# A twelve-sublayer decoder on eight cores: TensorE's idle products at the sublayer ends taken out

## The chip, the cores and the metric

The kernel runs on the eight cores of one Trainium2 chip. Each core works on its own two of the 16 sequences, with no exchange between cores. The metric is the device time in microseconds of the slowest core. Each core has TensorE (PE), VectorE (DVE), ScalarE (ACT), GpSimd (POOL) and SyncE (SP), which issues the DMAs.

## The reference

Input x is 16 sequences of 128 tokens with 256 features, and a context of the same shape. Four layers of three sublayers each add to x what they compute of its layer norm:

```
x = x + L0_attn(norm(x))         lightning attention, 16 heads of 128, blocks of 32
x = x + L0_xattn(norm(x), ctx)   channel attention, 16 heads of 8
x = x + L0_ffn(norm(x))          8 experts, top 2, and shared experts
x = x + L1_attn(norm(x))         power attention, 16 query heads, 8 key heads
x = x + L1_xattn(norm(x), ctx)   rotary attention over the context, 16 heads
x = x + L1_ffn(norm(x))          wide MLP with low-rank experts
x = x + L2_attn(norm(x))         sliding window attention with sinks, 32 heads
x = x + L2_xattn(norm(x), ctx)   attention to the context, one head
x = x + L2_ffn(norm(x))          one of 8 low-rank experts
x = x + L3_attn(norm(x))         causal attention of rank 32
x = x + L3_xattn(norm(x), ctx)   attention over columns
x = x + L3_ffn(norm(x))          16 experts, top 6, and shared experts
```

The norm is (x - mean) / sqrt(variance + 1e-5) over the features. The idle products write to a part of a PSUM bank that nothing reads, so they take no part in any result.

## The kernel before

Each sublayer is a function that registers one program for each engine (sync, gpsimd, tensor, scalar, vector). The function `program` puts them behind each other: the twelve sublayers form three parts, L0a to L0f, L1a to L1f, and L2a to L3f (`PARTS = (0, 3, 6)`). In a part every engine runs its programs in the order of the sublayers, and an engine goes into sublayer k after `wait_ge(core.sublayer_done, k)`. Between parts the semaphores are cleared and all engines meet in a barrier (L2986 in the profile). Tokens lie on partitions, x stays in SBUF as 128 x 2 x 256, and the weights are loaded ahead by SP.

The border between two sublayers runs as follows. The last real products of a sublayer go into a PSUM bank; VectorE adds them to x (`x_step`), takes the statistics (`begin_norm`, L212 to L216, or `begin_norms`, L231 to L242), GpSimd raises to the power -1/2 (`invert_deviation`, L251), VectorE writes the normalised x for each of the two sequences (L267), TensorE transposes it (L285), and ScalarE copies it out (L292 or L294). In expert sublayers the router's products follow (L332, L334, L338), and then the experts'. L1x begins with transposes of the context (L1746). L3x has no transposes and starts with its own products (L2678).

TensorE's own program has products whose result is never read. `keep_clock` (L189) multiplies the identity by itself, in full fp32, `count` times, into columns 256 to 383 of a bank; all such products stand under line L192. It is called in these places:
- at the end of sublayer k, behind its last product, with `STAY[k]` (L2947);
- at the head of the three parts, with `WARM` = 3, ahead of the first transposes (L281);
- in the chosen experts of L2f, twice with 2 (L1362, L1369);
- in `token_attention` (L2x and L3a), with 2 and with 5 (L2533, L2560);
- in `column_cross_attention` (L3x), with 7 (L2681).

They wait for no semaphore of their own and stand in TensorE's queue in program order, so a product behind them starts after them. A matmul of fp32 leaves two records in the profile.

Of the kernel before, what the change touches and what calls it, by code (L numbers as in the profile page):

```python
# [30 lines left out]
LN_EPS = 1e-5  # L31

WARM = 3
STAY = (0, 12, 14, 12, 12, 14, 12, 10, 10, 10, 10, 0)


class Sublayer:
# [151 lines left out]
def keep_clock(core, bank, count):  # L189

    for _ in range(count):
        core.nc.tensor.matmul(bank[:, D:D + P], core.ident, core.ident, start=True, stop=True)  # L192
# [2733 lines left out]
def program(nc, arrays):  # L2926
# [4 lines left out]
    with ExitStack() as ctx:  # L2931
# [4 lines left out]
        def in_turn(eng, name, part):  # L2936
            for k in part:
# [8 lines left out]
                if name == "tensor":  # L2946
                    keep_clock(core, core.bank[1], STAY[k])  # L2947

# [56 lines left out]
```

## Time and profile before

| | us |
|---|---|
| the two timed runs | 610.52 and 658.23 |
| their median | 634.38 |
| the profiled execution | 609.5 |
| span of its slowest core, 3 | 607.4 |
| span of its fastest core, 6 | 601.5 |
| TensorE busy on core 3 | 545.5 (90%) |
| VectorE busy | 375.5 (62%) |
| ScalarE busy | 329.9 (54%) |
| GpSimd busy | 261.3 (43%) |

The span is from the first to the last instruction of a core; the profiled execution's time is 2.1 us longer. Busy times overlap between engines. A TensorE product's duration is from its start until it leaves the array, and the next one starts before that, so durations of a group add up to more than its busy time. "Clock" or PEclk is the granted clock of TensorE as a share of full speed. Idle time of an engine is put down in brackets to what ended it.

### The profile page before, as it was taken

What the parts mean: (1) busy time and instruction counts of PE and PEld (TensorE: products, weight loads), DVE (VectorE), ACT (ScalarE), POOL (GpSimd) and SP (SyncE); (2) the same over time, 40 slices, a digit from 0 to 9 for tenths busy, and PEclk for the clock granted to TensorE, in tenths of its full rate; (3) what the DMA queues carried; (4) which work ended last, traced back from release to release, by engine and by line L of the source; (5) the groups of instructions that cost most, each with busy time, mean ns of one, the idle gap of its engine ahead of it and who ended that gap; (6) DMA issues with size and microseconds to landing.
All of it is one profiled execution on the core that took longest, in us unless ns stands there. A gap on an engine that the chain in (4) does not pass through costs nothing. (4 is left out here: it accounts for less than half of the span.)

```text
span 607.4 us, 11114 instructions; the slowest of 8 cores (601.5 to 607.4 us)
## 1 busy us (share of the span) xinstructions
PE 545.5 (90%) x3980; PEld 467.2 (77%) x3980; DVE 375.5 (62%) x1014; ACT 329.9 (54%) x782; POOL 261.3 (43%) x234
## 2 busy tenths in 40 slices
PE   4999977898799879998889998899888889999997
PEld 3999974554599779995447888887666678789997
DVE  2678766899455546677795663224785445675554
ACT  5877733998666365542457664331244532456563
POOL 2556534011358254411787753323353310135883
PEclk9999997799899999999999999699999999999999
DMA  8990009400091390004200003903100029700000
GB/s 265 309 292 7 2 1 282 152 1 2 28 315 84 107 317 2 3 1 158 87 1 2 0 3 103 297 1 162 64 1 1 2 68 320 254 1 2 2 1 19
DMA packets 4086, 56.43 MB, mean 93 GB/s; under 512 B 576, under 2 KB 832, under 8 KB 1856
## 3 DMA queue, kind: packets, MB, share of 16 engines
q1 hardware_dynamic: 4032, 55.72, 27.4%
q8 instruction: 33, 0.54, 0.4%
q14 instruction: 21, 0.17, 0.1%
HBM read 55.46 MB, written 0.26 MB: 92 GB/s over the span
## 5 line engine op out<-in xcount | busy, mean ns | idle before, releaser
L390 POOL TENSOR_TENSOR exact_parts<-arena,exact_parts 128x768 fp32r<-128x768 f32 x37 | 68.3, 1850 | 30.6 <-PE bank L1205 23.1
L251 POOL TENSOR_TENSOR norm_sb<-norm_sb,half_sb 128x1 f32<-128x1 f32 x24 | 13.8, 582 | 86.9 <-DVE norm_sb L216 45.4
L383 ACT ACTIVATE exact_parts<-arena 128x768 fp32r<-128x768 f32 (+1 forms) x43 | 34.7, 825 | 28.2 <-PE bank L1205 25.8
L192 PE MATMUL bank<-const_sb 128*128 128x128 f32 x300 | 39.6, 288 | 5.9 <-DMA const_sb<-in_const 4.3
L192 PEld LDWEIGHTS bank<-const_sb 128*128 128x128 f32 x300 | 38.5, 204 | 6.8 <-DMA const_sb<-in_const 4.3
L1170 PE MATMUL bank<-exact_parts 128*128 128x256 f32 x156 | 41.9, 289 | 0.0
L1171 PE MATMUL bank<-exact_parts 128*128 128x256 f32 x156 | 41.6, 288 | 0.0
L1271 DVE TENSOR_TENSOR exact_parts<-bank,exact_parts 128x256 fp32r<-128x256 f32 x39 | 16.5, 424 | 31.6 <-ACT exact_parts L1231 31.6
L1176 PE MATMUL bank<-exact_parts 128*128 128x256 f32 x156 | 32.0, 288 | 0.0
L917 ACT ACTIVATE arena<-arena 128x256 f32<-128x256 f32 x64 | 29.2, 507 | 5.0 <-DVE arena L984 5.0
L1171 PEld LDWEIGHTS bank<-exact_parts 128*128 128x128 f32 x156 | 30.6, 196 | 0.0
L1170 PEld LDWEIGHTS bank<-exact_parts 128*128 128x128 f32 x156 | 30.6, 196 | 0.0
L490 PE MATMUL bank<-exact_parts 128*128 128x256 f32 x96 | 26.5, 297 | 4.5 <-ACT exact_parts L589 4.5
L1474 POOL TENSOR_TENSOR exact_parts<-arena,exact_parts 128x768 fp32r<-128x768 f32 x8 | 16.2, 2026 | 27.9 <-ACT exact_parts L1605 27.9
L456 POOL TENSOR_TENSOR exact_parts<-arena,exact_parts 128x512 fp32r<-128x512 f32 x16 | 23.5, 1467 | 9.7 <-ACT exact_parts L589 9.7
L849 PE MATMUL bank<-const_sb,arena 128*128 128x128 f32 x128 | 21.2, 296 | 6.6 <-ACT arena L910 5.5
L984 DVE CUSTOM_DVE_ANT_0 arena<-arena 128x256 f32<-128x256 f32 x64 | 26.8, 456 | 0.0
L491 PE MATMUL bank<-exact_parts 128*128 128x256 f32 x96 | 25.7, 288 | 0.0
L755 POOL TENSOR_TENSOR arena<-ctx_features,arena 128x256 f32<-128x256 f32 x8 | 6.0, 759 | 44.4 <-PE bank L863 44.2
L1176 PEld LDWEIGHTS bank<-exact_parts 128*128 128x128 f32 x156 | 25.0, 197 | 0.0
L642 DVE TENSOR_TENSOR exact_parts<-arena,exact_parts 128x768 fp32r<-128x768 f32 x16 | 22.0, 1372 | 4.9 <-ACT exact_parts L589 4.9
L1951 ACT ACTIVATE arena<-arena 128x256 f32<-128x256 f32 x32 | 19.1, 596 | 10.8 <-DVE arena L2007 10.8
(404 smaller groups left out, 1836.5 us busy)
## 6 DMA issues: line engine op xcount, KB each, us to landing
arena<-in_w_L0a SPq DMA_DIRECT2D x7, 1280.0 KB, 22.8
arena<-in_w_L3late SPq DMA_DIRECT2D x1, 8064.0 KB, 29.6
arena<-in_w_L1a SPq DMA_DIRECT2D x1, 6280.0 KB, 23.1
arena<-in_w_L1x SPq DMA_DIRECT2D x1, 6272.0 KB, 21.9
arena<-in_w_L0f SPq DMA_DIRECT2D x1, 6088.0 KB, 22.8
arena<-in_w_L2a SPq DMA_DIRECT2D x1, 5914.0 KB, 22.4
arena<-in_w_L1f SPq DMA_DIRECT2D x1, 3608.0 KB, 13.6
arena<-in_w_L3f SPq DMA_DIRECT2D x1, 1552.0 KB, 12.3
```

Of the source, the lines that this page charges most:

```text
L192: core.nc.tensor.matmul(bank[:, D:D + P], core.ident, core.ident, start=True, stop=True)
L383: self.nc.scalar.activation(exact(self.high[:, i % self.slots, :]), self.chunk(i), ACT.Copy).then_inc(self.high_done, 1)
L390: on.tensor_tensor(exact(self.low[:, i % self.low_slots, :]), self.chunk(i), self.high[:, i % self.slots, :], ALU.subtract).then_inc(self. ...
L456: nc.gpsimd.tensor_tensor(low(r, part), pairs[:, r, lo:hi], wh[:, r % SLOTS, lo:hi], ALU.subtract).then_inc(wl_vo_done, 1)
L490: nc.tensor.matmul(bank, wide(high(h // 2, part))[:, i, k, :], xh[:, k, :], start=(k == 0), stop=False)
L491: nc.tensor.matmul(bank, wide(high(h // 2, part))[:, i, k, :], xl[:, k, :], start=False, stop=False)
L642: nc.vector.tensor_tensor(low(h // 2, f"qkg{h % 2}"), pairs[:, h // 2, lo:hi], wh[:, h // 2 % SLOTS, lo:hi], ALU.subtract).then_inc(wl_qkg ...
L917: last = nc.scalar.activation(probs[:, u % SM, half * D:(half + 1) * D], sm[:, u % SM, half * D:(half + 1) * D], ACT.Exp, bias=peak_neg[:, ...
L984: last = nc.vector.tensor_tensor_reduce(out=part, in0=part, in1=fill[:, half * D:(half + 1) * D], scale=1.0, scalar=3e38, op0=ALU.add, op1 ...
L1170: nc.tensor.matmul(banks[n], high[:, n * KD + k, :], xh[:, k, :], start=(k == 0), stop=False)
L1171: nc.tensor.matmul(banks[n], high[:, n * KD + k, :], xl[:, k, :], start=False, stop=False)
L1176: last = nc.tensor.matmul(banks[n], low[:, n * KD + k, :], xh[:, k, :], start=False, stop=(k == KD - 1))
```

## The change

The list STAY becomes twelve zeros. Its entries count the idle products at the end of each sublayer; the first and the last are zero in both kernels, so ten ends differ. WARM and the calls inside the sublayers are untouched.

```diff
--- before.py
+++ after.py
@@ -31,7 +31,7 @@
 LN_EPS = 1e-5
 
 WARM = 3
-STAY = (0, 12, 14, 12, 12, 14, 12, 10, 10, 10, 10, 0)
+STAY = (0,) * 12
 
 
 class Sublayer:
```

## Rows read from the trace of the kernel before

**Rows 1.** The page of the profile before, core 3.

```profile
span 607.4 us, 11114 instructions; the slowest of 8 cores (601.5 to 607.4 us)
...
PE 545.5 (90%) x3980; PEld 467.2 (77%) x3980; DVE 375.5 (62%) x1014; ACT 329.9 (54%) x782; POOL 261.3 (43%) x234
...
L192 PE MATMUL bank<-const_sb 128*128 128x128 f32 x300 | 39.6, 288 | 5.9 <-DMA const_sb<-in_const 4.3
```

**Rows 2.** Windows of L192 alone, core 3: from:to, length, busy (count), clock, DMA.

```profile
410.90:415.00 4.10, 3.31 (x29) 3.15 (x29) 1.00 0.00 0
...
495.40:499.40 4.00, 2.64 (x24) 2.45 (x22) 1.00 0.00 0
...
520.40:523.40 3.00, 2.22 (x20) 2.03 (x19) 1.00 1.03 366
```

**Rows 3.** Timeline, head of L0f, core 3: start, length, engine, line, count.

```profile
163.68 4.00 PE L192 MATMUL bank<-const_sb 128*128 128x128 f32 x24
...
166.09 0.41 DVE L267 TENSOR_SCALAR arena<-x_tokens,norm_sb 128x256 f32<-128x256 f32 x1 [0.44 <-POOL norm_sb L251]
...
167.51 0.60 PE L285 MATMUL bank<-const_sb,arena 128*128 128x128 f32 x4
```

**Rows 4.** Timeline, end of L1f and barrier, core 3.

```profile
410.78 3.29 PE L192 MATMUL bank<-const_sb 128*128 128x128 f32 x28
...
412.74 1.05 POOL L251 TENSOR_TENSOR norm_sb<-norm_sb,half_sb 128x1 f32<-128x1 f32 x2 [9.95 <-DVE norm_sb L242]
...
414.86 0.91 PE L192 MATMUL bank<-const_sb 128*128 128x128 f32 x6 [0.79 <-PEq L2986]
```

**Rows 5.** Windows, all engines, L0x, core 3: clock behind POOL's time.

```profile
98.00:100.00 2.00, 0.52 (x2) 0.00 (x0) 1.93 (x3) 0.59 (x1) 1.33 (x2) 1.00 1.14 341
...
102.00:104.00 2.00, 1.88 (x5) 1.49 (x6) 0.67 (x2) 0.60 (x1) 1.79 (x3) 0.50 1.06 365
```

**Rows 6.** Windows, heads of L1f and L2a, core 3.

```profile
372.00:384.00 12.00, 10.96 (x69) 10.58 (x68) 6.84 (x29) 6.00 (x10) 7.01 (x6) 0.74 0.81 257
...
405.00:420.00 15.00, 12.62 (x86) 11.31 (x86) 5.34 (x17) 3.26 (x7) 1.05 (x2) 1.00 0.04 16
```

**Rows 7.** Timeline of TensorE, first L285 of four sublayers, core 0.

```profile
497.23 0.41 PE L285 MATMUL bank<-const_sb,arena 128*128 128x128 f32 x2 [1.32 <-DVE arena L267]
...
506.20 0.41 PE L285 MATMUL bank<-const_sb,arena 128*128 128x128 f32 x2 [0.17 <-DVE arena L267]
...
521.75 0.84 PE L285 MATMUL bank<-const_sb,arena 128*128 128x128 f32 x4 [0.79 <-DVE arena L267]
...
540.45 0.41 PE L285 MATMUL bank<-const_sb,arena 128*128 128x128 f32 x2
```

**Rows 8.** Timeline of TensorE, first L285 of four sublayers, core 1.

```profile
497.87 0.41 PE L285 MATMUL bank<-const_sb,arena 128*128 128x128 f32 x2 [1.32 <-DVE arena L267]
...
507.43 0.41 PE L285 MATMUL bank<-const_sb,arena 128*128 128x128 f32 x2 [0.17 <-DVE arena L267]
...
521.91 0.83 PE L285 MATMUL bank<-const_sb,arena 128*128 128x128 f32 x4 [0.79 <-DVE arena L267]
...
540.63 0.41 PE L285 MATMUL bank<-const_sb,arena 128*128 128x128 f32 x2
```

**Rows 9.** Windows, head of L2f, core 0.

```profile
505.00:516.00 11.00, 10.11 (x67) 9.20 (x66) 5.86 (x28) 3.45 (x10) 0.88 (x2) 0.84 1.09 364
```

**Rows 10.** Windows, heads of L2x and L3f, core 1.

```profile
496.00:506.00 10.00, 8.00 (x48) 7.01 (x48) 6.70 (x27) 2.30 (x8) 0.79 (x2) 0.83 0.90 305
...
535.00:552.00 17.00, 16.11 (x113) 15.12 (x113) 10.82 (x44) 9.39 (x23) 6.69 (x5) 0.90 0.00 1
```

**Rows 11.** Spans and mean clocks of cores 0 and 1.

```profile
core 0: 604.3 us, clock 0.972
...
core 1: 605.9 us, clock 0.971
```

**Rows 12.** Groups of TensorE by line: L1x's wide products.

```profile
L1864 PE MATMUL bank<-arena,xn_features 128*128 128x512 f32 x48 | 22.2, 594 | 0.5 <-ACT xn_features L294 0.5
```

## The prediction

> **What bounds the kernel.** I read the page first. TensorE is busy 90% of a span of 607.4 us, and one group of its products does no work: L192, `keep_clock`, identity times identity, 300 records and 39.6 us [rows 1]. Each product leaves two records. The list STAY asks for 116 products at ten sublayer ends (12+14+12+12+14+12 and four times 10; its first and last entries were zero already), so 232 of the 300 records go, and 68 stay (18 of WARM at three part heads, 50 in the small attentions and in L2f). The 288 ns of one overlap with the next; 28 records stand in 3.29 us [rows 4], 0.118 us each, so about 27 us of TensorE time is removed, whatever the change's title counts as ends. The question is what it covered.
>
> The windows over single ends come next. At the ends of L1f, L2a and L2f the idle products fill 3.31 of 4.1, 2.64 of 4.0 and 2.22 of 3.0 us between the last real product and the next one, all at full clock [rows 2]. The next sublayer can't start earlier than its norm, a chain over VectorE and GpSimd (x added, statistics, L251, L267). So nearly all that is removed lies in a wait that stays. The price of the edit is therefore in two terms only: where the queue of idle products ended after the norm, and what the clock does in a gap that is now empty.
>
> **Term one, time given back.** At the head of L0f on core 3 the 24 records took 4.00 us from 163.68, longer than 28 take at full clock; the second L267 had started at 166.09 and took 0.41, but the transposes L285 waited until 167.51 [rows 3]. Of four transposes the last two need that second L267. They could start at about 166.6 and start at about 167.8: 1.2 us given back on this core. Where the 24 records run at full clock (24 x 0.118 = 2.8 us) I take 0.3. At the part ends a barrier comes after them: GpSimd's L251 ends at 412.74+1.05=413.79, the idle products at 410.78+3.29=414.07, and the next part's first product starts at 414.86 [rows 4]. The barrier can come 0.3 us sooner, if it waits for nothing else (0 if it does); twice, so 0.6. At the end of L1a the idle products are ahead of the context transposes L1746, whose copy shares ScalarE with the norm's; I take 0.1. At the other six ends the second L267 comes after the idle products: nothing. Sum: 1.9 us back on core 3, 1.0 on a core at full clock.
>
> **Term two, the clock.** Its two levels in the trace are 1.0 and 0.5 (2.4 and 1.2 GHz). Where TensorE has little to do it falls: on core 3 it was busy 0.52 of the 2 us from 98, at 1.00, and from 102 the clock stood at 0.50 [rows 5]. It falls even at some ends that have idle products: between 372 and 384 core 3 has a mean of 0.74, while the head of L2a, 405 to 420, has 1.00 [rows 6]. The cover is thus partial, and I expect that without it the clock falls at every end.
>
> What one fall costs is read by setting core 0 against core 1, which run the same code and fell in different places. First L285 to first L285 [rows 7, 8]:
> - L2x: 506.20-497.23=8.97 us on core 0, 507.43-497.87=9.56 on core 1, which had 0.83 in this stretch [rows 9, 10]. One fall: 0.6 us.
> - L2f: 15.55 on core 0 (clock 0.84), 14.48 on core 1. One fall: 1.1 us.
> - L3f to the end: with the spans 604.3 and 605.9 [rows 11], 63.9 on core 0, 65.3 on core 1 (clock 0.90). One fall: 1.4 us.
>
> Here the Trainium skill (TensorE: Matmul & The Clock Gate, "HAM oscillation") has a rule that speaks against this change: the loss is the time at the lower level times one half. The clock of 0.90 over 17 us is 3.4 us at half, so by that rule 1.7 us. The rows say 1.4, 1.1 and 0.6, since behind a norm TensorE also waits for others. Ten such falls would by the rule be 17 us, and with 1.9 us given back the time 625, an estimate from that page; I go by the rows.
>
> New falls of core 3, at heads that now run at full clock: L1x 1.4 and L2a 1.4 (the price of L3f, as both open with wide products back to back: the 48 of L1864 have 0.5 us of idle in all [rows 12]); L2f 1.1; L3a 0.6 (the same function as L2x) and L3x 0.6; L1a 0.6. For the last three no pair of cores gives a price: their bounds are 0 (all of it under another engine's work) and 1.4, and I take the L2x price as the nearest, because products and waits alternate there too. Sum 5.7.
>
> Falls that core 3 has already: at the heads of L0f, L1f, L2x and L3f, in the last two as core 1 has. An empty gap makes them begin sooner and end later. Bounds are 0 and one more fall at 1.4 each. I take 1.0 at L0f, whose clock is back up by its experts today, 0.5 at L1f, 0.3 at L2x and L3f: 2.1.
>
> Net on core 3: 5.7+2.1-1.9=5.9 us. The time is that of the slowest of eight, and the others start 1.5 to 3.1 us below it (cores 1 and 0 [rows 11]) but have more to lose, since core 0 did not fall at L0f, L2x or L3f: about 8.4 for it, 612.7 against 613.3 of span for core 3. For the slowest of eight such draws I add 1.0.
>
> The profiled execution took 609.5 us around its span of 607.4. The sum is 609.5+5.9+1.0=616.4; I say 616. The median of the two runs shown, 634.38, is no execution's time but the middle between 610.52 and 658.23; the profiled one belongs to the first, and so does my number.
>
> SP, ScalarE and the DMA queue issue nothing else and nothing is moved past another step. DMAs for later sublayers hang on `sublayer_done`, so they start later by as much as TensorE does, and no row here has TensorE waiting for weights.
>
> **Rivals.**
> 1. *The idle products don't hold the clock; not slower.* For: with them the clock still fell in four of ten heads on core 3, one of them with no gap at all between the idle products and L285. Against: core 3 passed six heads at full clock, and with TensorE sparse it fell each time. If so, only term one is left: 609.5-1.9=607.6, perhaps 610 with a fall or two more. It decides where the clock would fall anyway.
> 2. *Only the long gaps count.* The two part ends and the end of L2a have gaps of 4.0 us and over, the others mostly 2 to 3. Then new falls are at L1a 0.6, L2a 1.4 and a longer one at L2x 0.3: 2.3-1.9, about 610. The Trainium skill (same page, "Why this matters for your kernels") asks for short idle gaps between bursts, which is this rule; the trace of before has no gap of 2 to 3 us at an end that is empty, so it can't refuse it.
> 3. *The clock doesn't come back in the small attentions; slower by over 2%.* L2x, L3a and L3x have few real products between waits. If low level lasts through each of them, 9 us at the L2x price of 0.6 for 3.4 us is 1.6 each, 4.8 instead of the 1.5 counted, and L2f at three falls adds 2.1: 616.4+3.3+2.1=621.8, and with the upper bounds at L1a and the longer falls about 625. For: these stages are the sparsest. Against: core 1 fell in L2x and was back at full clock in L2f. It decides when the fall at L2x's head outlasts its scores.
> 4. *The edit does nothing* is excluded: the tensor program calls `keep_clock` with these numbers.
>
> **How the numbers follow.** My forecast has 0.62, rival 1 0.12, rival 2 0.10, rival 3 0.16. Two per cent of 610 is 12.2 us, about what a measurement can tell from no change, so the edge is at 622. The forecast with its unknown prices at their lower bounds gives 611, at their upper ones 621 to 623; the rivals add 608 below and 625 above. Range 608 to 625. Slower by over 2%: most of rival 3 and a little of mine, 0.19. Faster by over 2% would need 12 us back where 1.9 are blocked: 0.02. Within 2%: 0.79.
>
> **What would show it.** L192 down to 68 records. At each head, windows with a clock under 1.00 on nearly all cores, and L285 to L285 longer by 0.6 in L2x, 1.1 in L2f, and about 65.3 on every core from L3f to the end. The head of L0f earlier behind L872 by 0.3 to 1.2 us, the barriers by 0.3. If L2a's head stays at 1.00, rival 1 or 2 holds; if L3a and L3x show 0.5 for more than half their time, rival 3. A real product behind a new wait for weights would make all of it wrong.

## The result and the profile after

The changed kernel is slower. The median of its eleven timed executions is 625.1 us, and the ratio to the kernel before on the same chip is 1.0253 (95% interval 1.0219 to 1.0287). I had forecast a loss of 1.1% with the time between 608 and 625: the direction was right, the size less than half of what came, and 625.1 lies just outside the range. Some executions of the kernel before and of the experiments (none of the changed kernel) run with the clock of one die or both down throughout; they are left out of every ratio, and where the profiled execution was such a one, only its undisturbed cores are read.

The page of the profiled execution, core 6, with the lines that answer to [rows 1]:

```profile
span 625.7 us, 10650 instructions; the slowest of 8 cores (614.5 to 625.7 us)
...
PE 540.1 (86%) x3748; PEld 456.8 (73%) x3748; DVE 374.8 (60%) x1014; ACT 329.6 (53%) x782; POOL 261.2 (42%) x234
...
PEclk9999997899889799996999998798988987878999
```

and the group of TensorE by line for the idle products:

```profile
L192 PE MATMUL bank<-const_sb 128*128 128x128 f32 x68 | 12.2, 331 | 12.2 <-PEq L2986 7.4 <-DMA const_sb<-in_const 4.8
```

232 of the 300 records are gone. The page before shows core 3 and this one core 6, so busy times are to be compared on one core: on core 3 L192 fell from 39.6 to 12.5 us, but TensorE as a whole only from 545.5 to 533.0. 27 us of idle products left, and the real ones kept it busy for 13 to 15 us more, depending on how overlaps are counted. The slowest core's span grew by 18.3 us and the mean over the eight by 14.0 (604.7 to 618.7). The slowest, core 6, spent 40.6 us in L1f where the other seven spent 37.2 to 37.5; over twelve executions the mean of the eight is 617.7 and the slowest core 622.7.

Spans and mean clocks of four cores, to be set beside [rows 11]:

```profile
core 0: 616.7 us, clock 0.944
...
core 2: 619.1 us, clock 0.933
core 3: 618.0 us, clock 0.941
...
core 6: 625.7 us, clock 0.928
```

Core 0 had 0.972 of full clock and has 0.944: 2 x 0.028 x 604 = 34 us at half clock then, 2 x 0.056 x 617 = 69 us now. The mean over eight cores went from 34.0 to 78.5 us.

Where it went is a table by sublayer, each taken on every core from the end of its first L267 to that of the next sublayer's, and averaged over eight cores. The last two columns are for core 3 alone, on which the forecast was made; its column has the clock's terms, from which 1.9 us given back are still to be taken:

| sublayer | length before | after | at half clock before | after | core 3: forecast | core 3: measured |
|---|---|---|---|---|---|---|
| L0f | 41.3 | 43.1 | 0.2 | 9.3 | +1.0 | +0.6 |
| L1a | 74.1 | 76.3 | 3.4 | 10.6 | +0.6 | +2.5 |
| L1x | 93.4 | 94.6 | 0.0 | 4.6 | +1.4 | +1.4 |
| L1f | 37.1 | 37.7 | 5.5 | 8.3 | +0.5 | -3.7 |
| L2a | 85.8 | 87.1 | 4.3 | 7.5 | +1.4 | +2.7 |
| L2x | 9.1 | 9.6 | 0.9 | 3.4 | +0.3 | 0.0 |
| L2f | 14.8 | 17.0 | 0.9 | 6.8 | +1.1 | +2.6 |
| L3a | 10.5 | 11.5 | 0.0 | 2.3 | +0.6 | +1.6 |
| L3x | 8.2 | 9.3 | 0.0 | 3.2 | +0.6 | +1.3 |
| L3f | 65.1 | 66.2 | 3.3 | 6.8 | +0.3 | +1.2 |

The differences of the means sum to 13.1 us, with 44.3 us more at half clock: 0.30 us lost for each, or 1.0 for a fall of 3.4 us, what is given back included. L0a, which the edit does not touch, differs by 0.9 in these two executions, and L0x by nothing; so much is scatter, whose cause was not looked for.

The sharpest proof is inside one execution. TensorE's timeline of core 0 of the changed kernel, first L285 of L2x, L2f, L3a and L3f, as in [rows 7], and L3x's first products, L2678; the idle time in brackets is the emptied gap:

```profile
504.94 0.41 PE L285 MATMUL bank<-const_sb,arena 128*128 128x128 f32 x2 [4.00 <-DVE arena L267]
...
514.49 0.41 PE L285 MATMUL bank<-const_sb,arena 128*128 128x128 f32 x2 [2.40 <-DVE arena L267]
...
531.51 0.83 PE L285 MATMUL bank<-const_sb,arena 128*128 128x128 f32 x4 [3.02 <-DVE arena L267]
...
542.05 1.97 PE L2678 MATMUL bank<-xn_features,ctx_tokens 128*128 128x256 f32 x8 [2.68 <-DVE xn_features L267]
...
550.22 0.41 PE L285 MATMUL bank<-const_sb,arena 128*128 128x128 f32 x2 [2.13 <-DVE arena L267]
```

and core 2 of it:

```profile
531.42 0.83 PE L285 MATMUL bank<-const_sb,arena 128*128 128x128 f32 x4 [3.02 <-DVE arena L267]
...
543.45 3.75 PE L2678 MATMUL bank<-xn_features,ctx_tokens 128*128 128x256 f32 x8 [2.67 <-DVE xn_features L267]
...
553.82 0.41 PE L285 MATMUL bank<-const_sb,arena 128*128 128x128 f32 x2 [2.18 <-DVE arena L267]
```

The windows over these stretches, core 0 (busy time and count of PE, PEld, DVE, ACT, POOL, then the clock and the DMA):

```profile
505.00:515.00 10.00, 6.82 (x34) 5.45 (x34) 6.48 (x26) 2.30 (x9) 1.41 (x3) 0.83 1.00 342
515.00:532.00 17.00, 13.43 (x79) 12.52 (x80) 8.42 (x37) 5.84 (x15) 2.58 (x4) 0.80 0.95 310
532.00:543.00 11.00, 8.18 (x43) 5.96 (x44) 7.45 (x25) 5.76 (x13) 1.22 (x2) 1.00 0.22 94
543.00:551.00 8.00, 5.05 (x30) 3.86 (x28) 6.33 (x20) 3.95 (x12) 1.25 (x2) 0.97 0.01 2
551.00:566.00 15.00, 15.00 (x102) 14.97 (x103) 7.76 (x30) 8.01 (x18) 7.63 (x5) 0.79 0.01 1
```

and core 2:

```profile
534.00:546.00 12.00, 9.21 (x36) 6.58 (x35) 5.87 (x22) 5.30 (x11) 1.22 (x2) 0.78 0.07 28
546.00:556.00 10.00, 7.40 (x38) 6.24 (x37) 6.73 (x24) 4.28 (x12) 2.59 (x3) 0.83 0.00 0
```

L3a and L3x together take 550.22-531.51=18.71 us on core 0, with the clock up almost throughout. The kernel before took 540.45-521.75=18.70 there [rows 7]. They stand behind emptied gaps of 3.02 and 2.68 us, and L3x ends in one of 2.13, so an empty gap by itself costs nothing here. Core 2 has the same gaps and its clock fell: 553.82-531.42=22.40 us. All of the 3.7 us is clock.

In L2f the fall is long: 0.80 over 17 us is 6.8 us at half clock, and L2f takes 531.51-514.49=17.02 us, against 14.48 without a fall and 15.55 with one of 3.4 us before [rows 7 to 9].

### The profile page after: what moved, and what is told of

It is laid out like the page before. It is cut to its first block and busy times, and to the rows that moved or that the text cites. A ratio compares the mean times of both kernels' runs of the same rounds, so it can differ in the third digit from the quotient of the medians.

```text
span 625.7 us, 10650 instructions; the slowest of 8 cores (614.5 to 625.7 us)
## 1 busy us (share of the span) xinstructions
PE 540.1 (86%) x3748; PEld 456.8 (73%) x3748; DVE 374.8 (60%) x1014; ACT 329.6 (53%) x782; POOL 261.2 (42%) x234
## 5 line engine op out<-in xcount | busy, mean ns | idle before, releaser
L251 POOL TENSOR_TENSOR norm_sb<-norm_sb,half_sb 128x1 f32<-128x1 f32 x24 | 13.8, 582 | 92.3 <-DVE norm_sb L216 49.0
L1170 PE MATMUL bank<-exact_parts 128*128 128x256 f32 x156 | 43.4, 298 | 0.0
L1171 PE MATMUL bank<-exact_parts 128*128 128x256 f32 x156 | 42.8, 294 | 0.0
L1176 PE MATMUL bank<-exact_parts 128*128 128x256 f32 x156 | 32.8, 293 | 0.0
L490 PE MATMUL bank<-exact_parts 128*128 128x256 f32 x96 | 26.9, 300 | 6.3 <-ACT exact_parts L589 6.3
L1170 PEld LDWEIGHTS bank<-exact_parts 128*128 128x128 f32 x156 | 32.0, 205 | 0.0
L1171 PEld LDWEIGHTS bank<-exact_parts 128*128 128x128 f32 x156 | 31.9, 205 | 0.0
L456 POOL TENSOR_TENSOR exact_parts<-arena,exact_parts 128x512 fp32r<-128x512 f32 x16 | 23.4, 1466 | 11.5 <-ACT exact_parts L589 11.5
L849 PE MATMUL bank<-const_sb,arena 128*128 128x128 f32 x128 | 21.0, 292 | 7.3 <-ACT arena L910 5.7
L285 PE MATMUL bank<-const_sb,arena 128*128 128x128 f32 x40 | 10.4, 374 | 19.3 <-DVE arena L267 19.2
L491 PE MATMUL bank<-exact_parts 128*128 128x256 f32 x96 | 25.9, 290 | 0.0
L1176 PEld LDWEIGHTS bank<-exact_parts 128*128 128x128 f32 x156 | 25.7, 203 | 0.0
L2208 ACT COPY arena<-bank 128x512 f32<-128x512 f32 x16 | 8.6, 589 | 31.2 <-PE bank L2179 25.8
L1951 ACT ACTIVATE arena<-arena 128x256 f32<-128x256 f32 x32 | 18.9, 593 | 10.5 <-DVE arena L2007 10.5
L2107 POOL TENSOR_TENSOR arena<-arena 128x1024 f32<-128x1024 f32 x8 | 15.2, 1895 | 22.2 <-DVE arena L2258 22.2
## 6 DMA issues: line engine op xcount, KB each, us to landing
arena<-in_w_L1f SPq DMA_DIRECT2D x1, 3608.0 KB, 14.5
```

Source lines behind the costliest of these rows:

```text
L456: nc.gpsimd.tensor_tensor(low(r, part), pairs[:, r, lo:hi], wh[:, r % SLOTS, lo:hi], ALU.subtract).then_inc(wl_vo_done, 1)
L490: nc.tensor.matmul(bank, wide(high(h // 2, part))[:, i, k, :], xh[:, k, :], start=(k == 0), stop=False)
L491: nc.tensor.matmul(bank, wide(high(h // 2, part))[:, i, k, :], xl[:, k, :], start=False, stop=False)
L849: last = nc.tensor.transpose(t_bank[u % 2][:, kh * D + qh * P:kh * D + (qh + 1) * P], probs[:, u % SM, qh * D + kh * P:qh * D + (kh + 1) * ...
L1170: nc.tensor.matmul(banks[n], high[:, n * KD + k, :], xh[:, k, :], start=(k == 0), stop=False)
L1171: nc.tensor.matmul(banks[n], high[:, n * KD + k, :], xl[:, k, :], start=False, stop=False)
```

## The experiments

My theory at this point: an emptied gap lowers the clock, the fall belongs to the head behind the gap, and its length (6.8 us and more at many heads) is what I had mis-sized. The rivals are that only the long gaps count (rival 2 of the prediction), and that falls are handed on from one sublayer to the next. Times below are compared by the ratio to the kernel before on the same chip, which is at 609.7 us where the ratio of the changed kernel gives 625.1.

**Only the three long gaps filled.**

```diff
-STAY = (0, 12, 14, 12, 12, 14, 12, 10, 10, 10, 10, 0)
+STAY = (0, 0, 14, 0, 0, 14, 12, 0, 0, 0, 0, 0)
```

> Idle products kept only at the three ends with the longest gaps, those of L0f, L1f and L2a (14, 14 and 12); the other seven ends have none. Theory (every emptied gap drops the clock): the heads of L1a, L2a and L2x go back to their lengths of before, the other seven stay as in the changed kernel, so 625 less 2.2 for L1a, 1.4 for L2a and 0.5 for L2x, about 621; the clock is under 1.00 at the heads of L0f, L1x, L1f, L2f and L3f on nearly all cores. Rival (only the long gaps count): about the time of before, 608 to 611, and the clock at 1.00 in L2f and L1x on nearly all cores.

**Only the seven short gaps filled.**

```diff
+STAY = (0, 12, 0, 12, 12, 0, 0, 10, 10, 10, 10, 0)
```

> The complement: idle products kept at the seven ends with short gaps, none at the ends of L0f, L1f and L2a. Theory: only L1a, L2a and L2x are longer, by 2.2, 1.4 and 0.5: 610 plus 4.1, about 614. Rival (only the long gaps count): as slow as the changed kernel, about 625.

Ratios 1.0201 (1.0153 to 1.0248) and 1.0048 (1.0019 to 1.0077): 622 and 612.6 us. Rival 2 has fallen: the short gaps carry four fifths of the loss. The two losses, 2.0% and 0.5%, add up to the 2.5% of the whole change, so within these intervals the ends are independent. Windows of core 1, heads of L1a and L2f, with the long gaps filled:

```profile
200.00:216.00 16.00, 12.86 (x99) 11.51 (x97) 6.93 (x24) 9.13 (x17) 5.34 (x6) 1.00 0.63 249
508.00:527.00 19.00, 15.28 (x87) 13.74 (x88) 9.62 (x41) 6.57 (x16) 3.10 (x5) 0.77 0.85 294
```

and with the short ones filled:

```profile
200.00:216.00 16.00, 11.72 (x54) 10.85 (x55) 6.19 (x23) 7.31 (x13) 4.70 (x5) 0.68 0.69 251
504.00:523.00 19.00, 17.05 (x130) 15.30 (x130) 12.22 (x49) 6.64 (x16) 3.79 (x6) 1.00 0.96 342
```

On this core the clock is up at exactly the head whose gap is filled, and at 0.68 and 0.77 at the other. Two things did not go back with the long gaps filled. L1a is at 73.8 to 73.9 us on three cores, and at 74.8 to 75.0 on five, whose clock falls for 6.8 us from 2 us behind its first norm; the kernel before has a fall there on three cores. L2a keeps its clock at the head, but it falls twice further in, about 33 and 50 or 57 us behind the norm, on all eight cores, as on five in the kernel before, and L2a stays at 86.9 us, 0.2 below the changed kernel. A filled gap makes a fall behind it unlikely; it does not exclude it.

**Two ends emptied in the kernel before.**

```diff
+STAY = (0, 12, 0, 12, 12, 14, 12, 0, 10, 10, 10, 0)
```

> The kernel before with the idle products of two ends alone taken out, L0f's and L2x's, whose following sublayers L1a and L2f were priced too low. Theory (the cost belongs to its own head): L1a goes from 73.9 to about 76.3 and L2f from 14.5 to about 17.0, both with 6.8 us or more at half clock, all other sublayers as before, so 610 plus 4.6, about 614 to 615. Rival (L1a and L2f are longer only because the clock was already down from the sublayers ahead of them): both within 1 us of before, 611 at most.

Ratio 1.0076 (1.0047 to 1.0105), 614.3 us, as expected. In the profiled execution cores 0 to 5 are the undisturbed ones. On them L1a takes 75.9 to 76.5 us and L2f 17.3 to 17.6. The windows of core 0:

```profile
200.00:216.00 16.00, 12.42 (x60) 11.52 (x60) 6.15 (x20) 9.64 (x17) 6.51 (x7) 0.68 0.87 343
505.00:524.00 19.00, 17.78 (x110) 16.06 (x108) 10.08 (x40) 6.57 (x16) 2.58 (x4) 0.79 0.84 294
```

For these two heads the cost comes from their own gap: the sublayers ahead of them and behind them are like those of before on these cores, but for L2a on core 3, which takes 91.1 us with 17.1 at half clock. L2f costs even more here than in the changed kernel, where the clock had fallen in L2x 10 us sooner and come back.

**Half the idle products.**

```diff
+STAY = (0, 6, 7, 6, 6, 7, 6, 5, 5, 5, 5, 0)
```

> Half the idle products at each of the ten ends (6, 7, 6, 6, 7, 6, 5, 5, 5, 5), so the first half of each gap is filled and the second is empty. Theory: the clock is held at a part of the ends only and the falls that remain are shorter; between the two kernels, 614 to 619. Rival (the idle products must reach the norm's end to do anything): 624 or more. Rival (half is as good as all of them): 608 to 611.

Ratio 1.0136 (1.0094 to 1.0177), 618 us: halfway. It isn't half a fall everywhere but whole falls on some cores. L2f is 14.5 us on cores 1, 4 and 6, with none of it at half clock, and 16.9 to 17.0 on the other five with 6.8; L3x fell nowhere, L2x everywhere. Both rivals of this run are out, and the shorter falls that I expected did not come at L2f. This is also why a gap can't be priced from one core.

**The idle products at the heads of the parts taken out too.**

```diff
-WARM = 3
+WARM = 0
+STAY = (0,) * 12
```

> The changed kernel with the three idle products at the head of each part (WARM) taken out too. In the changed kernel they run at half clock, take 1.4 us instead of 0.9 and stand ahead of the transposes. Theory (behind an empty gap they only delay): L1a and L2a each start 0.3 to 0.5 us sooner, so about 1 us less than the changed kernel, 624. Rival (they bring the clock back sooner): L1a and L2a are longer by a further 1 us each, about 627.

Ratio 1.0301 (1.0269 to 1.0334), 628 us. The interval just overlaps that of the changed kernel, but the mean over the eight cores is 622.0 to 622.9 us in each execution against 616.5 to 619.1: slower, against my theory, by the amount of the rival but not by its mechanism. L1a is no longer (76.0 us against 76.3), and at its head nothing changed. L2a takes 93.0 us as a mean over eight cores against 87.1, with 22.6 us at half clock against 7.5. L3a and L3x, on the other hand, are at 10.5 and 8.2 us on all eight cores, with no time at half clock behind gaps as empty as in the changed kernel. The windows over L2a, core 0 of the changed kernel and of this one:

```profile
418.00:501.00 83.00, 75.58 (x546) 57.32 (x546) 47.50 (x97) 33.97 (x113) 28.24 (x19) 0.96 0.11 42
```

```profile
418.00:501.00 83.00, 75.93 (x509) 57.31 (x510) 45.48 (x89) 29.73 (x106) 27.83 (x18) 0.86 0.12 42
```

The added falls are inside L2a, about 20, 37 and 61 to 64 us behind its norm, not at its head. Why the missing three products move them there stays open; L2a has waits of 0.8 to 1.6 us ahead of its scores, and which of these end in a fall differs from core to core in the kernel before as well.

**Idle products behind the gap.** Does the fall at L2f last because transposes and router follow the gap? The end of L2x has none here, and six stand behind L2f's transposes.

```diff
-STAY = (0, 12, 14, 12, 12, 14, 12, 10, 10, 10, 10, 0)
+STAY = (0, 12, 14, 12, 12, 14, 12, 0, 10, 10, 10, 0)
...
+        if n == 8:
+            keep_clock(core, core.bank[7], 6)
```

> The kernel before, the end of L2x without idle products, and 6 idle products behind the transposes of L2f's head, into bank 7. In the run with two ends emptied (two_gone) L2f had 8.6 to 9.7 us at half clock and took 17.3 to 17.7 us. Theory (the fall begins in the gap but lasts as long as it does because transposes and router behind it are thin): the six shorten the fall by about 3 us, worth 1.2 us, and delay the router by up to 1.5 us: L2f between 16.5 and 17.5 with 6 to 7 us at half clock. Rival (the length of the fall is set by the gap alone): 8.6 to 9.7 us at half clock as there, and L2f longer by the delay, 18.5 or more. Rival (it is the number of idle products in the stretch that counts, wherever they stand): 14.5 to 15.5.

Core 0, first L285 of L2f and of L3a, and the windows from 505 to 525:

```profile
509.05 1.45 PE L285 MATMUL bank<-const_sb,arena 128*128 128x128 f32 x4 [2.40 <-DVE arena L267]
...
529.21 0.83 PE L285 MATMUL bank<-const_sb,arena 128*128 128x128 f32 x4 [0.79 <-DVE arena L267]
```

```profile
505.00:525.00 20.00, 16.99 (x87) 15.63 (x88) 8.79 (x36) 4.83 (x14) 2.30 (x4) 0.66 0.96 311
```

There were too few executions for a ratio, so this rests on one profiled execution. L2f takes 529.21-509.05=20.16 us; the four undisturbed cores (0, 1, 4, 5) show 19.0 to 20.2 with 9.5 to 12.5 us at half clock. My theory of the length has fallen: the fall became no shorter, and the six stood in TensorE's queue at half speed, ahead of the router. So what sets the length of a fall is not settled here. What is shown for L2f is that idle products ahead of the norm save 2.5 to 3 us against an empty gap, and six behind it add 1.4 to 2.9 us to the 17.3 to 17.6 that the empty gap gave with all else filled.

**Idle products at further waits.** If falls cost about 1 us for each 3.4, those that the kernel before has of its own should be worth filling.

```diff
+        keep_clock(core, core.bank[5], 6)        # L0x, ahead of the stacks
...
+                keep_clock(core, core.bank[5], 5)    # L0x, ahead of stack_queries(0)
...
+        keep_clock(core, core.bank[7], 5)        # L1f, ahead of low_done
...
+                keep_clock(core, core.bank[7], {1: 4, 3: 6, 5: 3}.get(u, 0))   # L2a, ahead of unit u
```

> The kernel before with further idle products at waits inside three sublayers where the clock falls in it: 6 and 5 in L0x around its first stacks, 5 in L1f ahead of the low-rank products, 4, 6 and 3 in L2a ahead of the scores of units 1, 3 and 5. Theory (the falls at these waits cost as those at the heads do): L2a at 84 us on all cores instead of 87 on most, L1f at 36.1 on all, L0x at about 70.5; 3 to 4 us less than before, 606. Rival (TensorE is the bound there, so the added products delay the real ones by what the clock gives back): within 1 us of before. Rival (slower): they stand ahead of products that were ready, 13 products of 0.23 us in L2a, so up to 3 us more.

Ratio 0.9941 (0.9921 to 0.996), 606 us. L2a is 83.7 us on all eight cores against a mean of 85.8, L1f 36.1 on all against 37.1, and L0x 70.4 against 71.5. All three were as expected, L2a with no fall left in it. The products at unit 5 write into a bank that holds sums at that time, so part of L2a's output is lost in this kernel and in the next.

```diff
-STAY = (0, 12, 14, 12, 12, 14, 12, 10, 10, 10, 10, 0)
+STAY = (4, 10, 14, 12, 10, 14, 17, 10, 13, 11, 10, 0)
...
+            if n == 5 and b == 0:
+                keep_clock(core, core.bank[1], 3)
```

> As the kernel before this one in the list, and the ends adapted to their gaps: 4 at the end of L0a, 10 at L0x, 10 at L1x, 17 at L2a, 13 at L2f, 11 at L3a, and 3 between the two pairs of transposes of L1f. Theory: in addition no fall at the head of L1f, L2x and L0x, so a further 1 to 2 us, 604 to 605. Rival (the ends were long enough): the same as the run with the inner ones alone.

Ratio 0.9927 (0.9903 to 0.9951): the interval holds 0.9941, the ratio of the run before it, so the adapted ends are not shown to add anything.

> The run with all fillings (all_fill) without the three idle products ahead of the scores of unit 5 in L2a, which write into a bank that holds sums at that time. Theory: the fall that they kept off L2a comes back on some cores, at 1.5 us each, the rest stays: 605 to 607 against 610 of the kernel before, and 18 to 20 us below the changed one. Rival (they made all of the gain): 609 to 610.

```diff
-                keep_clock(core, core.bank[7], {1: 4, 3: 6, 5: 3}.get(u, 0))
+                keep_clock(core, core.bank[7], {1: 4, 3: 6}.get(u, 0))
```

Ratio 0.9907 (0.9844 to 0.997), 604 us, a little less than expected: L2a is at 83.8 us on seven cores and has a fall on one (85.2). This version loses nothing of the output and beats both kernels, the one before by 0.9% and the changed one by about 3.4%. Page and two cores of it:

```profile
span 603.1 us, 11266 instructions; the slowest of 8 cores (595.6 to 603.1 us)
...
PE 545.8 (91%) x4056; PEld 470.9 (78%) x4056; DVE 375.1 (62%) x1014; ACT 329.2 (55%) x782; POOL 261.2 (43%) x234
```

```profile
core 0: 598.7 us, clock 0.988
core 1: 597.5 us, clock 0.988
```

It has 376 records of L192, 76 more than before, and only 16.8 us at half clock as a mean over the cores, where the kernel before has 34.0 and the changed one 78.5. TensorE is busy as long as before and the span is 4 us shorter.

## Why the prediction was right or wrong

**Right: what bounds the edit.** Nearly all of the removed 27 us lay in waits for the norm, and only two terms were left: time given back and the clock. The direction came out, and on core 3 the sign of each head's term but two (L1f and L2x).

**Term one, time given back.** Timeline of the changed kernel, core 0, head of L0f, answering to [rows 3]:

```profile
165.42 0.70 PE L872 MATMUL bank<-arena 128*128 128x256 f32 x2 [2.35 <-DVE arena L963]
...
168.32 0.41 DVE L267 TENSOR_SCALAR arena<-x_tokens,norm_sb 128x256 f32<-128x256 f32 x1 [0.44 <-POOL norm_sb L251]
...
168.79 0.69 PE L285 MATMUL bank<-const_sb,arena 128*128 128x128 f32 x2 [0.26 <-DVE arena L267]
```

The second pair of transposes now starts right behind the second L267, as forecast. From the end of that L267 to the first product of the router it is 0.4 us on cores 0 and 3, where it was 0.8 and 2.0 before: 0.4 and 1.6 given back, where I had counted 0.3 and 1.2. The barriers went the other way. The end of L0f and head of L1a, core 0, to be read beside [rows 4]:

```profile
207.75 1.05 POOL L251 TENSOR_TENSOR norm_sb<-norm_sb,half_sb 128x1 f32<-128x1 f32 x2 [6.52 <-DVE norm_sb L242]
...
209.66 1.62 PE L192 MATMUL bank<-const_sb 128*128 128x128 f32 x6 [3.71 <-PEq L2986]
...
211.07 1.06 PE L285 MATMUL bank<-const_sb,arena 128*128 128x128 f32 x4
```

From the end of L251 to the first product it is 209.66-208.80=0.86 us, against 414.86-413.79=1.07 before: 0.2 gained, 0.3 forecast. But the six records of WARM behind it then run at half clock, 1.62 us instead of 0.91, and stand ahead of the transposes. Net, the last product of L0f and the first transpose are 0.3 us further apart than before on this core and four others, and 0.2 closer on three. I had counted two barriers at -0.3 each and forgotten that the fall meets WARM.

**Where it failed: the length of the falls, and two of their prices.** The step was "one fall" of 3.4 us at each newly emptied end, at 5.7 us in all, with 2.1 us for all lengthening of the old ones. Most falls came out about twice as long. On core 3 L1a had 9.0 us at half clock and cost 2.5 us, not 0.6; L2a 5.9 us, 2.7 and not 1.4; L2f 6.8 us, 2.6 and not 1.1; and L3f had 3.4 us more than before, 1.2 and not 0.3. At L1x the one fall of 3.4 came, at the 1.4 forecast.

The size of one fall was wrong at L3a and L3x, where I took the price of L2x, 0.6, as the nearest. Core 3 has one fall in each. The same products as for core 0 above, and the windows over them:

```profile
529.83 0.83 PE L285 MATMUL bank<-const_sb,arena 128*128 128x128 f32 x4 [3.02 <-DVE arena L267]
...
541.96 3.59 PE L2678 MATMUL bank<-xn_features,ctx_tokens 128*128 128x256 f32 x8 [2.67 <-DVE xn_features L267]
...
551.43 0.41 PE L285 MATMUL bank<-const_sb,arena 128*128 128x128 f32 x2 [1.85 <-DVE arena L267]
```

```profile
530.00:542.00 12.00, 9.19 (x41) 6.02 (x40) 7.25 (x25) 4.90 (x13) 1.00 (x2) 0.85 0.08 26
542.00:552.00 10.00, 7.78 (x32) 5.79 (x32) 6.53 (x21) 4.76 (x12) 1.46 (x3) 0.84 0.01 2
```

L3a takes 541.96-529.83=12.13 us against 542.05-531.51=10.54 on core 0, and L3x 551.43-541.96=9.47 against 8.17: 1.6 and 1.3 us for one fall each, twice and more what I took, and about the upper bound of 1.4 that I had named.

Two readings of mine look better than they are. The mean of L2a rose by the 1.4 that I forecast only because five cores already had falls inside L2a before; core 3, for which I had forecast it, had none and lost 2.7. And core 3 had an unusually long L1f before (40.9 us, 13.7 at half clock), which went to 37.2: these 3.7 us of luck hide part of the miss in its total. Over the whole kernel a fall of 3.4 us costs 1.0, within the 0.6 to 1.4 that the rows gave.

The Trainium skill's rule (TensorE: Matmul & The Clock Gate, "HAM oscillation"), half of the time at the lower level, would make 22 us of the 44.3; the cores lost 13. That the estimate made with it, 625, lies beside the measured 625.1 is luck: it took ten falls of 3.4 us, 34 us at half clock in all, and charged too much for each. As in the forecast the rows are nearer for a core, since TensorE also waits for others there.

I bounded the lengthening only for the four falls that existed already, and not for the six new ones. The trace had a sign of longer falls: the clock was down behind sparse work [rows 5], and a head is a gap and then sparse work. But that this is what makes the falls long is not shown, and the run with idle products behind the gap speaks against it. The cause of the length stays open.

**A second, smaller miss: the slowest of eight.** I added 1.0 us. The profiled cores of before spread by 5.9 us and those of after by 11.2; over twelve executions the slowest core is 5.0 us above the mean of the eight, where it was 2.7 in the profile before. So 2.3 of the 15.6 us is spread, not mean. Core 3, on which I made the sum, went from 607.4 to 618.0, 10.6 and not 5.9, and the slowest core was another, core 6, which now had the long L1f (40.6 us, 13.7 at half clock) that core 3 had before.

**The rivals.** Rival 1 (the idle products don't hold the clock) is refused by the table and by the two complementary runs. Rival 2 (only long gaps) is refused: the seven shorter gaps, 0.97 to 3.02 us long on core 0, carry most of the loss. Core 0 passed L3a and L3x without a fall, and without WARM all eight did, so a gap of that length isn't always enough for a fall. Rival 3 ended on the side that came, slower by over 2%, but its mechanism is only partly there: L2x was at half clock for 3.4 of 9.6 us and was back by L2f, while on five cores L3a was low for 28% to 34% of its time and L3x for 36% to 60%. The largest rises of the mean, 6.2 of the 13.1 us, are at L0f, L1a and L2f, of which that rival named only L2f.

## What to carry to other kernels

Idle matrix products in a wait that nothing can shorten cost no time in this kernel and were worth 2.5%; their price is only what of them ends behind the event that the next real product waits for, and TensorE's busy share says nothing about that. When such work is taken out, price the clock by its time at the lower level, not by a number of falls: set cores or executions of the same stretch with and without a fall side by side, and don't carry the price of one stretch over to another. Put idle products ahead of the wait's end; at the one head where they were put behind it, they cost more than none. Look for further waits inside sublayers: filling them, and adapting the ends, gained 0.9% here. Write idle products only into a bank in which no sum is being built up: three in such a bank lost part of L2a's output.

## What the runs showed of the hardware

An empty gap of about 3 us has no fixed outcome: in the same kernel and execution, core 0 kept the clock through gaps of 3.02 and 2.68 us and core 2 lost it at both, at 3.7 us; in the kernel without WARM all eight cores kept it through both. Taking out the three idle products at L2a's head left the clock at the head as it was on core 0 and brought L2a's time at half clock from 7.5 to 22.6 us as a mean, by falls 20 to 64 us later; why stays open. With half the idle products, L2f was either untouched (14.5 us) or fell in full (17.0 us), and nothing in between. And a longer idle burst is not a remedy once the clock is down: six products behind the gap left 9.5 to 12.5 us of L2f at half clock, where 8.6 to 9.5 had been with the gap empty and nothing behind it.
